# Tree attention: longer spans of summed probabilities, and pairs of tiles added on GpSimd

## What was changed

Spans are up to 16 steps, so an item has four, of 4, 8, 12 and 16 steps; `key_order` then puts one diagonal tile of the last chunk at step 33 and not 34. Four times an item (steps 17, 27, 31 and 35, with the step after each) GpSimd adds two neighbouring ring slots, both of full width, into a new tile `pair`, and DVE adds `pair` into `sums` four steps later, in place of the two tiles. ACT waits for GpSimd before it writes such a slot again. One of the two `parts` tiles of the first stage moves to a shorter-lived scope, and its space holds `pair`. The adds of DVE go from 34 to 32 an item.

```diff
@@ -133,7 +133,7 @@
             core.queryT = early_sb("queryT", [P, S // CH, 4, CH], F16)
             core.value = early_sb("value", [P, S // CH, NT, P])
             core.vs = [early_sb(f"vs{n}", [P, NT, D]) for n in range(2)]
-            core.parts = [early_sb(f"parts{n}", [P, NT * H, 2, NF], F16) for n in range(2)]
+            core.last_parts = early_sb("last_parts", [P, NT * H, 2, NF], F16)
             core.f_turned = [early.enter_context(nc.semaphore(f"features_turned{n}")) for n in range(2)]
             core.featT = [early_sb(f"featT{n}", [P, H // 2, CH], F16) for n in range(2)]
             core.v_stored = [early.enter_context(nc.semaphore(f"v_stored{n}")) for n in range(2)]
@@ -221,7 +221,7 @@
         zs = [sb(f"zs{n}", [P, NT, NZ]) for n in range(2)]
         prods = sb("prods", [P, NT * H, NF])
         feat = sb("feat", [P, NT * H, NF])
-        parts = core.parts
+        core.parts = parts = [sb("first_parts", [P, NT * H, 2, NF], F16), core.last_parts]
         wk, wv = core.xw["o"], core.xw["q"]
         cs = sb("ctx_rows", [S2, B, D])
         cT = sb("ctx_turned", [P, ND, B * S2])
@@ -518,11 +518,10 @@
     B, S = core.B, core.S
     ITEMS = B * QUADS
     QC = S // CH
-    SPAN = 8
+    SPAN = 16
     STEPS = [(qc, kt) for qc in range(QC) for kt in key_order(qc, SPAN)]
     SPANS = [(qc, k, min(SPAN, NT * (qc + 1) - SPAN * k)) for qc in range(QC)
              for k in range((NT * (qc + 1) + SPAN - 1) // SPAN)]
-    ADDS = sum(size - 1 for _, _, size in SPANS)
     RING, HALVES, NUM, DEN = 5, 3, 6, 7
     LAG, DEN_LAG, AHEAD = 2, 5, 14
     PACKED = 4 * S // P
@@ -534,6 +533,33 @@
     def shares(n):
 
         return 1 if CH - first(*STEPS[n]) <= CH // 2 else 2
+
+    def start_of(g):
+        return sum(size for _, _, size in SPANS[:g])
+
+    def span_of(n):
+
+        g = max(g for g in range(len(SPANS)) if start_of(g) <= n)
+        return g, n - start_of(g)
+
+    PAIR_LAG = 4
+    pairs = []
+    for n in range(len(STEPS) - 1):
+        g, t = span_of(n)
+        if (2 <= t and t + 1 + PAIR_LAG <= SPANS[g][2] and first(*STEPS[n]) == first(*STEPS[n + 1]) == 0
+                and (not pairs or n >= pairs[-1] + PAIR_LAG)):
+            pairs.append(n)
+
+    def paired(n):
+        return n in pairs or n - 1 in pairs
+
+    adds = []
+    for n in range(len(STEPS)):
+        if span_of(n)[1] and not paired(n):
+            adds.append(n)
+        if n - PAIR_LAG in pairs:
+            adds.append(n - PAIR_LAG)
+    ADDS, PAIRS = len(adds), len(pairs)
 
     SHARES = sum(shares(n) for n in range(len(STEPS)))
     assert len(STEPS) % RING == 0 and SHARES % HALVES == 0
@@ -549,6 +575,7 @@
         sums = [sb(f"sums{n}", [P, 4, CH]) for n in range(2)]
         numer = [sb(f"numer{n}", [P, CH]) for n in range(2)]
         denom = [sb(f"denom{n}", [P, CH]) for n in range(2)]
+        pair = sb("probs_pair", [P, 4, CH])
         packed, den_d = core.packed, core.den_d
 
         stores, packed_loaded = core.numer_stores, core.packed_loaded
@@ -559,6 +586,7 @@
         pv_done = Steps(sem("pv_done"), len(STEPS))
         num_kept = Steps(sem("numerators_kept"), QC)
         added = Steps(sem("probs_added"), ADDS)
+        pair_made = Steps(sem("pair_made"), PAIRS)
         den_done = Steps(sem("den_done"), len(SPANS))
         den_kept = Steps(sem("denominators_kept"), QC)
         psum = core.psum
@@ -574,16 +602,8 @@
 
             return max(n for n, (qc, kt) in enumerate(STEPS) if c in (qc, kt // NT))
 
...
         def adds_before(g):
-            return sum(size - 1 for _, _, size in SPANS[:g])
+            return sum(span_of(n)[0] < g for n in adds)
 
         def places(n, u):
 
@@ -600,10 +620,13 @@
                 return h % 2, q0
             return h // 2, (h % 2) * (CH - q0)
 
-        def reads_of(n):
-
-            g, t = span_of(n)
-            return adds_before(g) + max(t, 1)
+        def add_of(n):
+
+            return adds.index(max(n, start_of(span_of(n)[0]) + 1)) + 1
+
+        def pair_of(n):
+
+            return pairs.index(n if n in pairs else n - 1) + 1
 
         def run(eng, at):
 
@@ -737,11 +760,11 @@
                 q0 = first(*STEPS[n])
                 if u == 0:
                     act.wait_ge(pv_done.sem, pv_done.part(j, n + 1 - RING))
-                    if n >= RING:
-                        act.wait_ge(added.sem, added.part(j, reads_of(n - RING)))
+                    item, before = (j, n - RING) if n >= RING else (j - 1, n - RING + len(STEPS))
+                    if paired(before):
+                        act.wait_ge(pair_made.sem, pair_made.part(item, pair_of(before)))
                     else:
-                        before = reads_of(n - RING + len(STEPS))
-                        act.wait_ge(added.sem, added.part(j, before - ADDS))
+                        act.wait_ge(added.sem, added.part(item, add_of(before)))
                 act.wait_ge(scored.sem, scored.part(j, shares_before(n) + u + 1))
                 heads, into = places(n, u)[:, :, q0:CH], probs[n % RING][:, 2 * u:2 * u + 2, q0:CH]
                 if shares(n) == 1:
@@ -769,6 +792,17 @@
 
             run(act, at)
 
+        @block.gpsimd
+        def _(pool):
+            pair_made.start(pool)
+            for j in range(ITEMS):
+                for n in pairs:
+                    pool.wait_ge(exped.sem, exped.part(j, shares_before(n + 2)))
+                    item, before = (j, pairs.index(n)) if pairs.index(n) else (j - 1, PAIRS)
+                    pool.wait_ge(added.sem, added.part(item, add_of(pairs[before - 1])))
+                    nc.gpsimd.tensor_tensor(pair[:], probs[n % RING][:], probs[(n + 1) % RING][:], ALU.add)\
+                      .then_inc(pair_made.sem, 1)
+
         @block.vector
         def _(dve):
             added.start(dve)
@@ -787,10 +821,22 @@
                     if q0:
                         nc.vector.tensor_copy(into[:, :, 0:q0], other[:, :, 0:q0])
                 else:
-                    dve.wait_ge(added.sem, added.part(j, adds_before(g) + t - 1))
+                    dve.wait_ge(added.sem, added.part(j, add_of(n) - 1))
                     other = into
                 nc.vector.tensor_tensor(into[:, :, q0:CH], other[:, :, q0:CH], tile[:, :, q0:CH], ALU.add)\
                   .then_inc(added.sem, 1)
+
+            def add_pair(j, n):
+                into = sums[span_of(n)[0] % 2]
+                dve.wait_ge(pair_made.sem, pair_made.part(j, pair_of(n)))
+                dve.wait_ge(added.sem, added.part(j, add_of(n) - 1))
+                nc.vector.tensor_tensor(into[:], into[:], pair[:], ALU.add).then_inc(added.sem, 1)
+
+            def sum_step(j, n):
+                if span_of(n)[1] and not paired(n):
+                    add_tile(j, n)
+                if n - PAIR_LAG in pairs:
+                    add_pair(j, n - PAIR_LAG)
 
             def keep_denominators(j, qc):
                 dve.wait_ge(stored.sem, stored.part(j, qc - 1))
@@ -804,10 +850,10 @@
             def at(j, n, more):
                 if not more and n == len(STEPS) + DEN_LAG:
                     scale_tree_context(nc, core, dve, 0)
-                if n < len(STEPS) and span_of(n)[1]:
-                    add_tile(j, n)
-                elif more and n >= len(STEPS) and span_of(n - len(STEPS))[1]:
-                    add_tile(j + 1, n - len(STEPS))
+                if n < len(STEPS):
+                    sum_step(j, n)
+                elif more:
+                    sum_step(j + 1, n - len(STEPS))
                 for qc in range(QC):
                     if n == last_of(qc) + DEN_LAG + 1:
                         keep_denominators(j, qc)
```

## What the kernel has to compute

```python
def _L0_attn_ref(x, Wp, bp, Wv, Wo):            # 16 heads, depth 5
    paths = jax.nn.sigmoid(x @ Wp + bp).reshape(Bc, Tc, H, Dt).transpose(0, 2, 1, 3)
    agree = pq * pk + (1.0 - pq) * (1.0 - pk)    # pq, pk: paths of query and key
    sim = jnp.cumprod(agree, axis=-1).sum(axis=-1) / Dt
    sim = jnp.where(causal_mask[None, None], -jnp.inf, sim)
    attn = jax.nn.softmax(sim, axis=-1)
    V = (x @ Wv).reshape(Bc, Tc, H, dh).transpose(0, 2, 1, 3)
    ctx = jnp.einsum('bhqk,bhkd->bhqd', attn, V)
    ctx = ctx.transpose(0, 2, 1, 3).reshape(Bc, Tc, d)
    return ctx @ Wo
x = _layernorm(x + _L0_attn_ref(...), axis=-1)
x = _layernorm(x + _L0_xattn_ref(...), axis=-1)
x = _layernorm(x + _L0_ffn_ref(...), axis=-1)
```

## The kernel as it stood

| what | value |
|---|---|
| median of three runs | 1664.18 us (1651.3 to 1666.0) |
| the profiled execution | 1659.44 us, span 1657.6 us |
| busy over the span | PE 1543.3 us (93%), DVE 1389.4 us (84%), ACT 918.6 us (55%), POOL 267.2 us (16%) |
| exponentials, line 750 (ACT) | 576, 524.5 us busy |
| adds into `sums`, line 792 (DVE) | 272, 520.1 us busy |
| one item: reciprocal of line 802 at 560.05 us to the next at 631.08 us | 71.0 us |

### Its profile

How to read it: one execution, slowest core, us unless ns; L and a number is a source line. 1 busy time by engine, 2 the same in 40 slices (tenths; PEclk the granted TensorE clock), 3 DMA queues, 4 the chain that set the end, 5 groups by cost and what they waited for, 6 DMA issues and landing times. The chain is left out here.

```text
span 1657.6 us, 37961 instructions
## 1 busy us (share of the span) xinstructions
PE 1543.3 (93%) x15777; PEld 821.4 (50%) x15806; DVE 1389.4 (84%) x1557; ACT 918.6 (55%) x1068; POOL 267.2 (16%) x276
## 2 busy tenths in 40 slices
PE   7999799999999999996989999998989699999997
PEld 5777344444454454443545555454555244444443
DVE  2566599999999999994889999899786599999995
ACT  2222699999999999990233333332433344444442
POOL 0000000000000000001123223223122034444444
PEclk9999899999999999997999999999998899999998
DMA  6999833426153541603547356555420354544443
GB/s 198 243 235 225 230 67 92 111 55 137 49 124 85 131 112 47 141 18 107 154 103 182 102 144 154 122 152 135 109 55 1 96 114 115 115 113 115 114 108 77
DMA packets 318893, 198.30 MB, mean 120 GB/s; under 512 B 159483, under 2 KB 282363, under 8 KB 318741
## 3 DMA queue, kind: packets, MB, share of 16 engines
q1 hardware_dynamic: 318741, 196.08, 47.6%
HBM read 117.92 MB, written 42.47 MB: 97 GB/s over the span
## 5 line engine op out<-in xcount | busy, mean ns | idle before, releaser
L750 ACT ACTIVATE probs<-psum 128x1024 f32<-128x1024 f32 (+1 forms) x576 | 524.5, 1000 | 50.8 <-PE psum L680 23.6
L792 DVE TENSOR_TENSOR sums<-sums,probs 128x2048 f32<-128x2048 f32 (+2 forms) x224 | 414.5, 1851 | 20.8 <-ACT probs L750 1.4
L680 PE MATMUL psum<-queryT,keyT 128*32 128x512 f16 (+3 forms) x5120 | 335.4, 349 | 9.7 <-ACTq L42 9.2
L696 PE MATMUL psum<-probs,value 128*32 128x512 f32 (+3 forms) x2560 | 296.6, 530 | 15.5 <-ACT numer L755 13.7
L680 PEld LDWEIGHTS psum<-queryT,keyT 128*32 128x32 f16 x5120 | 156.0, 97 | 207.5 <-issue 122.4
L1510 PE MATMUL psum<-ternaryT,xqT 128*128 128x512 bf16 x1011 | 226.7, 381 | 16.2 <-DMA xqT<-xq 12.8
L1541 ACT ACTIVATE hid<-psum,undo 128x512 f32<-128x512 f32 x128 | 87.5, 685 | 157.2 <-PE psum L1510 157.2
L1510 PEld LDWEIGHTS psum<-ternaryT,xqT 128*128 128x128 bf16 x1024 | 100.5, 98 | 138.7 <-DMA xqT<-xq 13.2
L1238 POOL TENSOR_TENSOR rstd<-moments,eps 128x4 f32<-128x4 f32 x16 | 5.7, 358 | 871.3 <-DVE moments L1326 871.3
L320 PE MATMUL psum<-w_vz,xT 128*128 128x296 f32 x512 | 133.7, 415 | 0.0
L1168 PE MATMUL psum<-resT,xw_q 128*128 128x512 f32 x256 | 117.6, 614 | 13.5 <-ACT qT L1216 7.3
(11 more groups left out here) (110 smaller groups left out, 1906.5 us busy)
## 6 DMA issues: line engine op xcount, KB each, us to landing
keyT<-feat_d SPq DMA_DIRECT2D x128, 128.0 KB, 2.9
queryT<-feat_d SPq DMA_DIRECT2D x64, 256.0 KB, 4.4
v_d<-vs SPq DMA_DIRECT2D x32, 256.0 KB, 5.0
feat_d<-featT SPq DMA_DIRECT2D x8, 1024.0 KB, 4.5
value<-v_d SPq DMA_DIRECT2D x32, 256.0 KB, 5.7
ctxT_d<-numer SPq DMA_DIRECT2D x32, 256.0 KB
tree_ctxT<-ctxT_d SPq DMA_DIRECT2D x8, 1024.0 KB, 8.9
tree_inverse<-inverse_d SPq DMA_DIRECT2D x32, 256.0 KB, 8.3
```

Of the source, the lines that this page charges most:

```text
L680: last = nc.tensor.matmul(to[k:k + 32, bank, at:at + CH - q0], keyT[:, kt // NT, h, keys:keys + 32], queryT[:, qc, h, q0:CH], start=True, ...
L696: last = nc.tensor.matmul(psum[32 * h:32 * h + 32, NUM, q0:CH], value[:, kt // NT, kt % NT, 32 * h:32 * h + 32], probs[n % RING][:, h, q0:CH],
L750: nc.scalar.activation(into, heads, ACT.Exp, scale=1.0 / DEPTH).then_inc(exped.sem, 1)
L792: nc.vector.tensor_tensor(into[:, :, q0:CH], other[:, :, q0:CH], tile[:, :, q0:CH], ALU.add)\
```

## Forecast, written ahead of the run

PE, DVE and ACT were almost full in tree attention, DVE not holding ACT; 2.5 us of ACT's gaps plus 3 us of PE's waits gave 5.5 us off a start between 1659.4 and 1664.2: 1657 us, range 1638 to 1668.

## Timing with the edit

Change in run time: +6.2%.

The changed kernel takes 1761.63 us (median of 4, 1759.46 to 1764.44), against 1660.29 us for the kernel before (median of 4): 1.0617 times as long, 95% interval 1.056 to 1.0673. That is 101 us more. The profiled execution took 1762.87 us.

The account below looks back on a forecast made before the run.

Parts of the forecast that it names:

- What DVE and PE are relieved of: Tree attention: DVE goes from 34 to 32 adds an item, freeing 37 us over eight items; PE gets 17 us.
- That this relief is worth little: Tree attention: little of the freed work lies on the path, so the kernel gets only 5.5 us faster.
- The fast rival: ACT's 0.18 us gaps are ring waits for DVE; all 31 us idle may go, to 1630 us; over 1% faster 0.23.
- That DVE's adds keep their length: DVE's adds in tree attention were counted at 2.29 us each, with no lengthening beside GpSimd in the sum.
- the strongest way to the other side: Pair add over 7.5 us or DVE's adds slowed; ACT waits 2 us at 32 pairs: 1720 us; over 1% slower 0.08.
- GpSimd's own add, 3.9 us: GpSimd's add of a pair in tree attention should take 3.9 us, scaled from 2322 / 1232 x 2048.
- the ring of five slots, into which ACT writes, holds: ACT fills three more steps of about 1.9 us each before needing the pair's first slot, so it should not wait.
- That DVE has little slack: DVE waits twice for ACT in an item, 0.43 and 0.68 us, so it is not what ACT waits for.

## Review

### Why the prediction was wrong

The main cause of the measured outcome, 101 us more: each add that the change gives to GpSimd reads two tiles of SBUF, and for that time DVE's adds, which read two tiles of SBUF as well, stand still. DVE's adds lost 130 us in this way, 4.1 us for each of the 32 pairs of tiles, and got back only the 37 us of the adds that they were relieved of. With GpSimd adds of a tile to itself put into the unchanged kernel, where nobody waits for them, its time rose by 102 us; with memsets of about the same length in their place it took 1.0023 times as long (0.9995 to 1.005), which can't be told from no change.

The Trainium skill has this, on the page "SBUF — State Buffer", section "Who interferes with whom": "A DVE instruction with two SBUF inputs contends with a GpSimd instruction that reads SBUF", and not with one that only writes. The runs agree in both halves: an add of DVE of 2.29 us took 6.43 us beside GpSimd's add, and 2.29 us beside its memsets.

Point by point:

- **What DVE and PE are relieved of.** The prediction counted 34 adds falling to 32 in each of the 8 items (rounds) of tree attention, 37 us of DVE in all, and 17 us of PE. This was right as a count of work.
- **That this relief is worth little.** The prediction held that ACT and PE set the pace with DVE just behind, so that saving 37 us of DVE brings 5.5 us. This held: with GpSimd's add replaced by a single memset of 1.8 us the kernel took 1655.11 us, 0.9986 (0.9956 to 1.0017) of before. Even with no slowed add and almost no wait for GpSimd the change would have gained nothing that can be measured. The fast rival, that the short gaps of ACT are waits for DVE and would go, was wrong too: the idle time before ACT's full exponentials was 42.4 us in that run, against 45.0 before.
- **That DVE's adds keep their length. This is the step that failed.** The sum used 2.29 us for each of the 32 adds and 3.9 us for GpSimd's, as if the two ran side by side. The lengthening of DVE's adds stood in the sum at nothing, without a reason. The prediction named "slows DVE's adds" only as the strongest way to the other side, with ACT waiting 2 us a pair (a figure from no row), 1720 us, and a chance of 0.08 for slower. DVE's adds lost 4.1 us for each pair.
- **GpSimd's own add, 3.9 us, and that the ring of five slots, into which ACT writes, holds.** The shortest add took 4.57 us and the mean was 5.2 us, as it also waits for a DVE add in flight. This failed too, though it shows less in the outcome. With three memsets in place of GpSimd's add, which hold a pair's slots for 5.5 us, the kernel took 35 us more than before without one slowed add; with one memset, 1.8 us, nothing. The prediction asked only whether ACT would catch up with GpSimd. It left out that GpSimd must also wait until DVE has read the previous pair: with three memsets this held GpSimd back 16 times of 32, and then ACT waited 13.2 us and DVE 13.7 us for GpSimd. These two are not all of the 35 us; the rest was not traced.
- **That DVE has little slack.** The prediction read 1.1 us of idle time an item and drew from it that DVE was not what ACT waits for. That was true, and beside the point: the same number says that there are at most 9 us in all for DVE to lose before it goes into the time, and the runs don't show even these. With two adds more an item (spans of sixteen steps, no pairs) the kernel took 41 us more, for 38 us of added DVE work.

Could it have been seen beforehand? The trace of the kernel before has both numbers, in the cross attention. Its timeline for GpSimd and then DVE:

```profile
896.48 4.51 POOL L1246 TENSOR_TENSOR res<-res,bo_all 128x2048 f32<-128x2048 f32 x1 [5.40 <-PE psum L1164]
```

```profile
897.99 4.30 DVE L1354 TENSOR_TENSOR soft<-soft,top 128x1232 f32<-128x1232 f32 x1
```

The first is an elementwise add of GpSimd of the very size of a pair: 4.51 us. The prediction scaled another GpSimd product of 128 x 1232 to 3.9 us in its place. The second is a DVE instruction with two SBUF inputs beside it: 4.30 us, where the median of that line is 1.442 us. GpSimd is done at 900.99, and DVE 1.3 us later. All seven instructions of this line that ran beside such a GpSimd add took 4.3 to 5.4 us. The GpSimd product that the prediction leaned on lasts 2.25 us at the median, and it looked undisturbed because of what DVE mostly does beside it:

```profile
905.39 2.25 POOL L1252 TENSOR_TENSOR soft<-soft,inv 128x1232 f32<-128x1232 f32 x1 [4.40 <-DVE inv L1361]
```

```profile
905.34 1.44 DVE L1349 TENSOR_TENSOR soft<-psum,cap 128x1232 f32<-128x1232 f32 x1
```

Here DVE takes one input from PSUM and one from SBUF, and neither is longer. But the same product does hold up a DVE instruction with a single SBUF input, which takes 0.43 us at the median:

```profile
879.19 2.75 POOL L1252 TENSOR_TENSOR soft<-soft,inv 128x1232 f32<-128x1232 f32 x1 [4.04 <-DVE inv L1361]
```

```profile
879.87 2.35 DVE L1306 TENSOR_SCALAR ternary<-ternary 128x1024 bf16<-128x1024 bf16 x1
```

With 4.51 us for GpSimd's add and one DVE add standing still through most of it, an estimate of what 32 pairs cost DVE is up to 144 us, against 37 us freed: up to 107 us slower.

The Trainium skill, on the page "GPSIMD Engine Reference", section "3.1 Elementwise — side-by-side cycle accounting", gives 4497 ns for GpSimd's and 2293 ns for DVE's add of 2048 fp32 elements; the trace agrees (4.51 us and 2.29 us).

In the changed kernel DVE's rows leave little for slots held too long: with DVE's longer adds and the adds that it was relieved of counted, its idle time rose by only 8 us in the stage. Not settled is what GpSimd's hold of 4.57 us and more would cost if no add of DVE were longer. No run has that length; 5.5 us cost 35 us and 1.8 us nothing.

### What to carry to other kernels

Moving elementwise work from DVE to GpSimd doesn't pay where DVE's instructions beside it have two inputs in SBUF: these are held up while GpSimd works on its own, so each microsecond given to GpSimd is nearly one taken from DVE, and a GpSimd add is about twice as long as DVE's own (4.57 against 2.29 us). One input is no guarantee: a DVE instruction with a single bf16 tile from SBUF took 2.35 us in place of 0.43 beside GpSimd's product. Before such a move, look in the trace for DVE lines whose longest instruction is far above their median, and see what GpSimd does beside it. And where an engine waits only 1 us in 71, ask what it costs to slow it before what it brings to relieve it.

### What the runs showed of the hardware

- A GpSimd add and a DVE add that both read two tiles of SBUF take turns, a whole instruction at a time: a DVE add of 2.29 us that came second took 6.43 us, and a GpSimd add of 4.57 us that came second took 6.33 us.
- A GpSimd add of one tile to itself took 3.60 us at its shortest and held DVE up for 3.1 us on the mean; of two different tiles, 4.57 us and 4.1 us. Why the former is shorter was not tried.
- A GpSimd memset of 128 x 2048 fp32 takes 1.81 us, and leaves DVE's adds at 2.29 us.
- Beside a GpSimd product of 128 x 1232, a DVE instruction with one input from PSUM and one from SBUF kept its 1.44 us, and a DVE `tensor_scalar` of one bf16 tile of 128 x 1024 in SBUF took 2.35 us in place of 0.43.
